# Finishing the last two weight slabs by token tiles, and loading all own x tiles before the query weights

## The edit

**End.** The last 16 groups (slabs 6 and 7 of base) run in the order of `LAST`: token tile 0 gets its last group as the fourth of the 16, the next five follow every second group, the last two one after the other. The last piece of weights gets a place of its own (`piece_x`, in the space of the router weights). `ostage` goes from four buffers to sixteen, in the space of `ln2T`, which is laid out by token tile for that; `zst` moves, keeps four buffers, and its loads no longer wait for group 120. Each tile's last layernorm follows its last group on ScalarE and VectorE.

**Start.** The first eight query units are heads 0 to 3 with both halves in turn. The first four query weight loads wait for x tiles 5, 6, 7, 8 (before: 2, 4, 5, 6). The eight own tiles carry no query unit: the transposes of tile i are woven with `kv` of tile i - 1. Each halo tile is woven with one query unit, and a second follows.

**Between.** The first two early Wo groups wait for one rope unit each (63, then 64), where the first waited for both.

```diff
+LAST = [(6, 0), (6, 1), (6, 2), (7, 0), (6, 3), (7, 1), (6, 4), (7, 2), (6, 5), (7, 3), (6, 6), (7, 4), (6, 7), (7, 5), (7, 6), (7, 7)]
+def place(n):
+    if n < 112:
+        return n // 8, n % 8
+    return 8 + LAST[n - 112][0], LAST[n - 112][1]
...
 def q_unit(U):
-    if U < 8:
-        return U % 4, U // 4
     return U // 2, U % 2
...
-    attn_T = sb("attn_T", (128, H, TOWN), BF16, RA)
-    ln2T = sb("ln2T", (128, KT, TOWN), BF16, RA)
+    attn_T = sb("attn_T", (128, NT, H, 128), BF16, RA)
+    ln2T = sb("ln2T", (128, NT, KT, 128), BF16, RA)
-    ostage = [sb(f"ostage_{i}", (128, 1024), F32, RING + 8192 + 4096 * i) for i in range(4)]
+    ostage = [sb(f"ostage_{i}", (128, 1024), F32, RA + 4096 * i) for i in range(2 * NT)]
...
+        def stage(t, k):
+            if k < 2:
+                return ostage[2 * t + k]
+            return ostage[2 * max(t - 1, 0) + k - 2]
...
                 for h in range(H):
                     if h < 4:
-                        i = (2, 4, 5, 6)[h]
+                        i = 5 + h
                         gpsimd.wait_ge(s_x[i % 3][1], 16 * (i // 3 + 1))
...
+                    if g == 48:
+                        gpsimd.wait_ge(s_r, NT)
+                        gpsimd.dma_start(out=piece_x[:, :, :], in_=base_l[7, 3]).then_inc(s_wx, 16)
...
-                gpsimd.wait_ge(s_g, 120)
...
+                def tile_with_query(i, U):
+                    for k in range(KT):
+                        if k in (0, 16):
+                            transposes(i, k // 8)
+                            transposes(i, k // 8 + 1)
+                        q_matmul(U, k)
...
-                for i in range(NTX):
-                    transposes(i)
-                    if i >= 4:
-                        for k in range(KT):
-                            q_matmul(i - 4, k)
-                    kv(i)
-                    if i >= 1:
-                        k_transpose(i - 1)
+                for g in range(4):
+                    transposes(0, g)
+                for i in range(1, 3):
+                    for g in range(4):
+                        transposes(i, g)
+                    kv(i - 1)
+                    if i >= 2:
+                        k_transpose(i - 2)
+                for i in range(3, 8):
+                    tile_with_kv(i)
+                    k_transpose(i - 2)
+                kv(7)
+                k_transpose(6)
+                for i in range(8, NTX):
+                    tile_with_query(i, 2 * i - 16)
+                    for k in range(KT):
+                        q_matmul(2 * i - 15, k)
                     kv(i)
-                    if i >= 1:
-                        k_transpose(i - 1)
+                    k_transpose(i - 1)
...
+                            if early % 30 == 0:
+                                tensor.wait_ge(s_qr, 63 + early // 30)
                             if early == 0:
-                                tensor.wait_ge(s_qr, 64)
...
-                for t in range(NT):
-                    fin_stats(t)
-                    for k in range(4):
...
+                for n in range(112, 128):
+                    s, t = place(n)
+                    group_stats(n)
+                    if s == 15:
+                        fin_stats(t, n)
+                        for k in range(4):
...
                     for k in range(4):
-                        if t >= 1:
-                            scalar.wait_ge(s_os[k], 16 * t)
+                        if k >= 2 and t < 2:
+                            scalar.wait_ge(s_os[0][k - 2 if t == 0 else k], 16)
+                        elif k >= 2:
+                            scalar.wait_ge(s_os[t - 1][k - 2], 16)
```

More of the change, by code:

```diff
@@ L45, in q_unit @@
 def q_unit(U):
-    if U < 8:
-        return U % 4, U // 4
     return U // 2, U % 2
 def q_index(h, half):
-    return half * 4 + h if h < 4 else 2 * h + half
+    return 2 * h + half
 def fill_upto(s):
@@ L138, in build_program @@
     piece = [sb(f"piece_{i}", (128, 8, OC), BF16, RING + 8192 * i) for i in range(7)]
-    ostage = [sb(f"ostage_{i}", (128, 1024), F32, RING + 8192 + 4096 * i) for i in range(4)]
-    zst = [sb(f"zst_{i}", (128, 1024), BF16, RING + 8192 + 16384 + 2048 * i) for i in range(4)]
+    ostage = [sb(f"ostage_{i}", (128, 1024), F32, RA + 4096 * i) for i in range(2 * NT)]
     krT = sb("krT", (128, TEXT), BF16, M1)
@@ L170, in build_program @@
     xb = [sb(f"xb_{i}", (128, 2048), BF16, M1 + 15072 + 4096 * i) for i in range(2)]
+    zst = [sb(f"zst_{i}", (128, 1024), BF16, M1 + 15072 + 2048 * i) for i in range(4)]
+    piece_x = sb("piece_x", (128, 8, OC), BF16, M1 + 2272)
     rope_before, rope_after, rope_done = rope_counts()
@@ L212, in build_program @@
         s_zl = [sem(f"s_zl{i}") for i in range(4)]
-        s_os = [sem(f"s_os{i}") for i in range(4)]
+        s_os = [[sem(f"s_os{t}_{k}") for k in range(4)] for t in range(NT)]
+        s_wx = sem("s_wx")
         def ln1T_tile(k0, k1, i):
@@ L232, in _ @@
                 load_x(0)
+                load_x(1)
                 sync.dma_start(out=ck[0][:, :], in_=ck_l[0]).then_inc(s_ck[0], 16)
                 sync.dma_start(out=ck[1][:, :], in_=ck_l[1]).then_inc(s_ck[1], 16)
-                load_x(1)
                 sync.dma_start(out=kb[:, :], in_=kb_in[:, :]).then_inc(s_const, 16)
@@ L241, in _ @@
                     load_x(i)
-                    if i == 3:
+                    if i == 4:
                         sync.dma_start(out=cos_s[:, :], in_=cosT[:, :]).then_inc(s_rot, 16)
@@ L247, in _ @@
                     sync.wait_ge(s_bl, 8 * (h + 1))
-                    sync.dma_start_transpose(out=attn_T[:, h, :].rearrange("p (b r) -> p b r", b=NT), in_=bl[h & 1][:, :, :].rearrange("p b d -> p (b d)")).then_inc(s_at[h & 1], 16)
+                    sync.dma_start_transpose(out=attn_T[:, :, h, :], in_=bl[h & 1][:, :, :].rearrange("p b d -> p (b d)")).then_inc(s_at[h & 1], 16)
                 def load_xb(t, hf):
@@ L271, in _ @@
                         sync.wait_ge(s_add, 4 * t + k + 1)
-                        sync.dma_start(out=out_hbm[t * 128:(t + 1) * 128, 1024 * k:1024 * k + 1024], in_=ostage[k][:, :]).then_inc(s_os[k], 16)
-                for k in range(4):
-                    sync.wait_ge(s_os[k], 16 * NT)
+                        sync.dma_start(out=out_hbm[t * 128:(t + 1) * 128, 1024 * k:1024 * k + 1024], in_=stage(t, k)[:, :]).then_inc(s_os[t][k], 16)
+                for t in range(NT):
+                    for k in range(4):
+                        sync.wait_ge(s_os[t][k], 16)
             @block.gpsimd
@@ L309, in load_piece @@
                     gpsimd.dma_start(out=piece[g % 7][:, :, :], in_=src).then_inc(s_w[g % 7], 16)
-                for g in range(64):
+                for g in range(63):
                     if 36 <= g < 39:
@@ L335, in _, with transposes @@
             def _(tensor):
[L336 to L344, removed]
+                def transposes(i, g):
+                    G = 4 * i + g
+                    tensor.wait_ge(s_app, 2 * i + g // 2 + 1)
+                    if G >= 2:
+                        tensor.wait_ge(s_tpe, G - 1)
+                    for k in range(8):
+                        mm = tensor.transpose(psT[G & 1][:, k * 128:(k + 1) * 128], xt[:, (8 * g + k) * 128:(8 * g + k + 1) * 128], identB[:, :])
+                    mm.then_inc(s_tp, 1)
                 def q_matmul(U, k):
@@ L354, in q_matmul, with kv_matmul, tile_with_kv @@
                         mm.then_inc(s_q, 1)
+                def kv_matmul(i, k):
+                    if k == 0:
+                        tensor.wait_ge(s_tpe, 4 * i + 4)
+                        if i >= 2:
+                            tensor.wait_ge(s_vev, i - 1)
+                    if i == 0 and k % 8 == 0:
+                        tensor.wait_ge(s_wkv[k // 8], 16)
+                    mm = tensor.matmul(ps[2 + (i & 1)][:, 0:256], ln1T_tile(k, k + 1, i)[:, 0, :], wkv[:, k, :], start=(k == 0), stop=(k == KT - 1))
+                    if k == KT - 1:
+                        mm.then_inc(s_kv, 1)
                 def kv(i):
-                    tensor.wait_ge(s_tpe, 4 * i + 4)
-                    if i >= 2:
-                        tensor.wait_ge(s_vev, i - 1)
                     for k in range(KT):
[L361 to L364, removed]
+                        kv_matmul(i, k)
+                def tile_with_query(i, U):
[4 more added lines that the diff above has]
+                        q_matmul(U, k)
+                def tile_with_kv(i):
+                    for k in range(KT):
+                        if k in (0, 16):
+                            transposes(i, k // 8)
+                            transposes(i, k // 8 + 1)
+                        kv_matmul(i - 1, k)
                 def k_transpose(i):
@@ L403, in group_matmul @@
                 def group_matmul(n, k):
-                    s, t = n // 8, n % 8
+                    s, t = place(n)
                     g = 4 * s + k // 8
```

(60 more changed lines are left out.)

## The computation

```python
x = x + layernorm(attn(layernorm(x)))      # D = 4096, 32 query heads of 128, one k/v head
x = x + layernorm(ffn(layernorm(x)))       # F32 in and out

def attn(x):      # Q = x Wq^T, K = x Wk^T, V = x Wv^T, rope on Q and K
    # windows of 512 keys every 256 tokens: sigmoid(QK*scale) / row sum, times V;
    # the two windows over a token are blended linearly
    return out @ Wo.T
def ffn(x):       # dense base_W, plus low-rank experts, top 2 of 8
    return x @ base_W.T + 2 * inc
```

## Baseline

| what | value |
|---|---|
| time, median of 3 runs | 1760.99 us (1758.07 to 1761.1) |
| the profiled execution's own time; span of its slowest core (3) | 1757.67 us; 1756.1 us |
| spans of the eight cores | 1740.8 to 1756.1 us |
| TensorE busy with matmuls | 1634.1 us, 93% of the span |
| VectorE, ScalarE busy | 695.6 us, 638.6 us |
| idle of TensorE ahead of the Wo groups (L411, `attn_T`) | 9.1 us, of which 4.3 us ended by VectorE's rope line L566 |
| DMA, mean over the span | 110 GB/s |

### Profiler output for the unedited kernel

The page is one execution under the profiler, slowest core; times in us unless marked ns, Lnnn a source line. Parts: engine busy times, 40 slices in busy tenths (PEclk is TensorE's granted clock), DMA queues, the critical chain, the costliest instruction groups (busy, mean ns, idle before and its releaser), DMA issues.

```text
span 1756.1 us, 28089 instructions; the slowest of 8 cores (1740.8 to 1756.1 us)
## 1 busy us (share of the span) xinstructions
PE 1634.1 (93%) x9824; PEld 868.9 (49%) x9824; DVE 695.6 (40%) x1960; ACT 638.6 (36%) x1063; POOL 79.9 (5%) x155
## 2 busy tenths in 40 slices
PE   2799999999999999999999999998999999999990
PEld 1555565666666566544444444444654444444440
DVE  3465467666677666730010001037721000000244
ACT  3766455555555555520000000039510000000244
POOL 0000000000000000000000000000000000000011
PEclk9899999999999999999999999998999999999995
DMA  9975376666654433465435542587543553255299
GB/s 250 260 226 110 57 103 100 92 98 99 85 91 72 76 65 63 71 103 83 77 58 96 96 66 52 99 174 224 134 70 57 99 99 56 50 93 99 62 266 271
DMA packets 67688, 193.28 MB, mean 110 GB/s; under 512 B 38240, under 2 KB 40800, under 8 KB 51808
## 3 DMA queue, kind: packets, MB, share of 16 engines
q0 software_dynamic: 18784, 121.74, 41.5%
q1 hardware_dynamic: 47328, 68.44, 14.0%
q10 hardware_dynamic: 1440, 1.31, 0.3%
HBM read 271.26 MB, written 33.55 MB: 174 GB/s over the span
## 4 chain that ended last, share of the span: by engine, by line
PE 81%; DMA 12%; ACT 3%; issue 2%; DVE 1%; ACTq 0%; POOL 0%; DVEq 0%; SPq 0%; POOLq 0%
PE ps_all L411 40%; PE ps_all L352 25%; PE ps_all L399 5%; PE ps_all L383 5%; DMA piece<-wo_l 4%; DMA out<-ostage 3%; PE ps_all L363 3%; DMA wkv<-wkv_l 2%; DMA piece<-base_l 1%; ACT ostage L912 1%; PE ps_all L490 1%; PE ps_all L473 1%; DMA xb<-xb_scratch 1%; ACT ln1T L755 1%; PE ps_all L421 1%
## 5 line engine op out<-in xcount | busy, mean ns | idle before, releaser
L352 PE MATMUL ps_all<-ln1T,wq 128*128 128x512 bf16 x2048 | 504.6, 380 | 0.0
L411 PE MATMUL ps_all<-piece,attn_T 128*128 128x512 bf16 x2048 | 449.9, 381 | 9.1 <-DVE rt L566 4.3
L411 PE MATMUL ps_all<-piece,ln2T 128*128 128x512 bf16 x2048 | 454.4, 379 | 0.6 <-DMA piece<-base_l 0.5
L613 DVE BATCH_NORM_STATS2 bnp<-proj 128x6 f32<-128x512 bf16 x128 | 87.8, 692 | 669.7 <-ACT proj L796 669.7
L768 ACT ACTIVATE sig<-ps_all,kb 128x512 bf16<-128x512 f32 x384 | 263.1, 687 | 243.8 <-PE ps_all L383 242.8
L411 PEld LDWEIGHTS ps_all<-piece,attn_T 128*128 128x128 bf16 x2048 | 200.3, 98 | 252.2 <-issue 17.9
L796 ACT ACTIVATE proj<-ps_all 128x512 bf16<-128x512 f32 x128 | 75.9, 596 | 680.0 <-PE ps_all L411 352.1
L411 PEld LDWEIGHTS ps_all<-piece,ln2T 128*128 128x128 bf16 x2048 | 199.2, 98 | 240.0 <-issue 3.3
L352 PEld LDWEIGHTS ps_all<-ln1T,wq 128*128 128x128 bf16 x2048 | 200.2, 98 | 162.6 <-issue 1.1
L383 PE MATMUL ps_all<-qT,krT 128*128 128x256 bf16 x768 | 144.7, 273 | 2.0 <-ACT sig L768 2.0
L399 PEld LDWEIGHTS ps_all<-v_sb,sig 128*128 128x128 bf16 x1536 | 100.3, 98 | 31.2 <-issue 2.2
(11 more groups left out here) (86 smaller groups left out, 788.3 us busy)
## 6 DMA issues: line engine op xcount, KB each, us to landing
wq<-wq_l POOLq DMA_DIRECT2D x32, 1024.0 KB, 10.5
piece<-wo_l POOLq DMA_DIRECT2D x32, 1024.0 KB, 15.5
piece<-base_l POOLq DMA_DIRECT2D x32, 1024.0 KB, 15.2
xst<-x_ext SPq DMA_DIRECT2D x24, 1024.0 KB, 16.0
out<-ostage SPq DMA_DIRECT2D x32, 512.0 KB, 7.9
xb_scratch<-x_ext POOLq DMA_DIRECT2D x8, 1024.0 KB, 18.3
xb<-xb_scratch SPq DMA_DIRECT2D x16, 512.0 KB, 7.1
z_scratch<-proj SPq DMA_DIRECT2D x16, 512.0 KB, 7.7
```

What stands on the lines that cost most here:

```text
L352: mm = tensor.matmul(ps[6 + (U & 1)][:, :], wq[h & 3][:, k, :], ln1T[:, k, 512 * half:512 * half + 512], start=(k == 0), stop=(k == KT - 1))
L411: mm = tensor.matmul(GB[n % 4][:, :], src[:, k, t * 128:(t + 1) * 128], piece[g % 7][:, k % 8, :], start=(k == 0), stop=(n < 64 and k == K ...
L613: vector.bn_stats(bnp[:, t, s, :], proj[:, t, s * OC:(s + 1) * OC]).then_inc(s_st, 1)
```

## Expected

The prediction put the stakes at the two ends, with TensorE's matmul time unchanged between and DMA nearly full at the end. It summed 1761 - 22 (end) - 4 (start) - 3 (rope wait) = 1732 us, range 1718 to 1746.

## Measured

The kernel now needs 0.84% less time.

| | before | changed |
|---|---|---|
| time, median | 1759.92 us (4 runs) | 1744.92 us (4 runs, 1743.9 to 1746.48) |
| ratio, 95% interval | | 0.9916 (0.9899 to 0.9934) |
| profiled execution: slowest core, its span | 3, 1756.1 us | 6, 1744.7 us |
| last kv matmul of the first stage, median of 8 cores | 185.1 us | 202.6 us |
| first long run of Wo groups begins, median | 770.1 us | 781.4 us |

The kernel is 15 us faster. By the profiled executions the end gave 22 us, the start cost 17.5 us, and the stretch between them gave 6 us: together 10.6 us, near the 11.4 us by which the two profiled spans differ.

The account below looks back on a forecast made before the run.

Parts of the forecast that it names:

- End: After tile 5 finishes, 8.4 MB of output and z remain, 32 us at 264 GB/s, ending near 1734: 22 us saved.
- the first output: At the kernel's end, the new group order was to finish the first token tile about 28 us earlier.
- Start: First stage, up to the last kv: ends at 181 instead of 185.1 us, 4 us saved, called uncertain.
- tile 8 is transposed near 103: First stage: tile 5's x lands about 65 us, then 8 to 10 us a tile brings tile 8's transposes near 103.
- The halo tiles: First stage: each costs two query units, kv and transposes, 19.3 us; four of them take 77 us.
- The rope wait: Wait of 4.3 us in the profile table; changing it was to give up to 3 us.
- The way to be slower that was named: First stage: query loads delay tile 8 some 20 us, half clock costs 14 us; about 1766 us; slower given 0.03.

## Review

### Why the prediction held within its range and was wrong on the start

The prediction was 1732 us, 29 less than before; 1744.9 was measured, 15 less, about half of it and 1 us inside the upper bound of its range (1718 to 1746). The end came out as reckoned, the start 21.5 us worse, and the range was wide enough to hold that. The main cause of the gain is the order of the last sixteen groups, worth 25 us with the rest of the new end and nothing without it (1734.1 and 1760.2 us); a start that costs 17.5 us instead of giving 4 takes more than half of it back.

- **End: predicted 22 us, measured 22.** The argument was volume: when the sixth tile is done, 8.4 MB of output and z are still to move, 32 us at the 264 GB/s that the end showed before. From TensorE's last matmul to the end of the span it took 23.2 us, against 45.1 before (medians of the cores). The new end alone brought the kernel to 1734.1 us (ratio 0.9858, 0.9836 to 0.988). With all its buffers and layouts but the old group order the kernel took 1760.2 us (0.9998, 0.9984 to 1.0012): it is the order that pays, since it puts stores into a stretch where DMA stood still in that kernel (a share of 0.00 from 1640 to 1660 us, against 211 GB/s with the new order). One size was off without harm to the sum: the first output was to come 28 us earlier and came 36 us earlier, since the first tile's last group moved up by five groups.
- **Start: predicted 4 us gained, measured 17.5 us lost.** This is the step that failed: "tile 8 is transposed near 103", reckoned from the landing of x at 8 to 10 us a tile. It came at 128.7 us. Own tiles took 11.8 to 13.2 us each, and VectorE waited for none of tiles 3 to 8. The term left out is a wait on the way from one tile to the next. A closed loop between ScalarE and TensorE set the pace: weaving a tile's transposes with the kv of the tile before puts the end of that kv behind the transposes, and ScalarE's program has the eviction of that v ahead of the next tile's normalisation. With TensorE's old order for the own tiles, a tile took 10.0 us until tile 8 and the kernel 1737.8 us; with only the v and k evictions moved one tile back on ScalarE, a tile took 9.0 us where no load held it up, and the kernel 1733.2 us (0.9847, 0.9826 to 0.9868). So the loop is 12 to 13.5 of the 17.5 us. Where the prediction started from did hold: with either repair VectorE took tile 5's statistics from 64 us on without a wait. The start alone on the kernel before cost 16 us (1775.6 us).
- **Even without the loop the start did not gain.** With either repair the first stage ends at 189 to 190 us, 4 to 5 us after the 185 of before. In the kernel before, ScalarE was the busiest engine beside DMA while own tiles ran, 17.7 of 20 us (window 60 to 80 us):
```profile
60.00:80.00 20.00, 16.38 (x141) 12.41 (x140) 10.98 (x30) 17.72 (x24) 1.06 (x2) 0.84 1.01 247
```

A tile took 9.8 us, all but 0.66 us of it ScalarE's work (its busy time is the fourth number with a count, 17.72), and a query unit on a tile hid that behind 13.7 us of TensorE work. Eight tiles without query units put it on the path. Loads come late as well: x for tile 8 was there only at 109 us with TensorE's old order for the own tiles, and with the later evictions VectorE waited 9.3 us for a table of the rope of k, whose load ScalarE issues behind those evictions. Whether an earlier issue would let the start gain was not tried. The Trainium skill, Perfetto Trace Analysis, section Identifying the Most-Contended Engine, finds the engine to look at by the share of time that it executes, and calls this for ScalarE also a fair measure of how near it is to its limit. That row agrees, with ScalarE at 17.72 of 20 us. Going by ScalarE's 9.8 us a tile instead of the landing times, tile 3's `xt` at 60.9 us and five more tiles give 110 instead of 103.
- **The halo tiles: predicted 77 us for four, measured 75.8.**
- **The rope wait: predicted up to 3 us, measured about 5.** The idle time of 4.3 us that VectorE's rope line ended ahead of the Wo groups is gone. From the last kv to the first long run of Wo groups it takes 578.8 us with the new wait, 584.2 with the new start and 585.2 with the new end, each with the old wait. No run has the new wait alone.
- **The way to be slower that was named** was a loss of 34 us at the start by query loads that delay x, and by a low clock. A loss came, half as large, and by another mechanism. The low clock is there: the granted clock averaged 0.75 and 0.76 from 80 to 120 us, and the first sixteen kv of a tile took up to 3.6 us, the second sixteen 1.9. But it does not set the pace: with TensorE's old order for the own tiles the kv of a tile took 5.3 us, about as long as the two halves together, and a tile took 10.0 us.

### What to carry to other kernels

Where the last transfers bind, order the last computation so that the first finished piece comes early: count the bytes still to be moved at each finish, and look for a stretch of idle DMA to put them in. Before weaving work of tile i with that of tile i - 1 on one engine, follow each other engine's program order: an eviction that used to be ready can close a loop between the two, and moving it one tile back opens it. Work that hides another engine's pace is not free to move: check which engine is nearly full in that stretch.

### What the runs showed that was not expected

The cores of one kernel end TensorE's work in two groups some 10 us apart (before: four at 1698.7 to 1699.8, four at 1708.8 to 1710.3) and the kernels of all runs show two such groups. Some 5 to 8 us of it arise between the first long Wo run and the first router matmul (before: 448.9 to 449.8 us on the four cores that end early, 454.4 to 457.1 on the others), where the residual is formed. Which group the slowest core is in moves the metric; the cause was not tried.
